# The rotary step in a buffer of its own, identity transposes in TensorE's foreseen gaps, and new order tables

## The diff under test

The rotary step now works in `turned`, a view of `hl` as plain floats, and `tmp` has three tiles and serves the softplus alone. The products go into the four tiles of `hl`; the high part is written to tiles 2 and 3, the low part over tiles 0 and 1. VectorE's first product of a rotation waits for the stores of the rotation before; ScalarE's `hi` no longer does. `SCRATCH` and `scratch_free` are gone; `dt` waits only for the `delta` before it. `plan()` notes, for each TensorE task that takes a bank, the time between the moment at which TensorE and the bank are both free and the task's foreseen start, and a count of transposes of the identity is worked out from half of that time at 0.11 us each. TensorE issues them into the task's own bank after the wait for the bank and ahead of the wait for the task's inputs. `y_out` lies elsewhere in SBUF. Some 60 numbers in the order tables are new.

```diff
 WEIGHT = {'pe': {...
-        'xproj': 9.9,
-        'ct': 2.7,
+        'xproj': 13.9,
+        'ct': 0.1,
...
-        't': 1.3,
+        't': -2.2,
...
-        'rz': 0.5,
-        'wo': 0,
+        'rz': -4.9,
+        'wo': 5.9,
...
-         'wtot': 4.7,
+         'wtot': 14.5,
...
-          'xc': 6.7,
-          'hscale': -2.1,
+          'xc': -4.2,
+          'hscale': -9.2,
...
-        'wload': -0.2,
+        'wload': 7.6,
...
   'rot': [-159.0, -151.4, -144.8, -131.0, 10.4, 13.4, 20.4, 23.4],
-  'hi': [-149.8, -130.6, 14.8, 24.8],
-  'lo': [-146.0, -129.8, 16.2, 26.2],
+  'hi': [-153.1, -133.9, 11.5, 21.5],
+  'lo': [-142.7, -126.5, 19.5, 29.5],
...
+FILL, FILL_US = 0.5, 0.11
...
     elif kind == "rot":
         b, n, half = a
         yield "pe", 3.5, [act("ln1b", b, LT - 1), sp("wload", CHUNK_OF[kind, b, n])]
-        yield "dve", 1.4, [pe(*item)] + ([dve("rot", b, n, 0)] if half else [])
+        yield "dve", 1.4, [pe(*item)] + ([dve("rot", b, n, 0)] if half else [sp("lo", *divmod(4 * b + n - 1, 4))] if b or n else [])
...
     elif kind == "hi":
-        yield "act", 1.1, [pool("rot", b, n, 1)] + ([sp("lo", *divmod(i - 1, 4))] if i else [])
+        yield "act", 1.1, [pool("rot", *a, 1)]
...
-        if engine == "pe" and (item[0] == "dt" or item[0] == "rot" and item[3] == 0) and scratch:
+        if engine == "pe" and item[0] == "dt" and scratch:
             if scratch[-1] not in over:
                 return None
             at = max(at, over[scratch[-1]])
...
+        if (engine, item) in last_use:
+            room, n = bank()
+            fill[item] = int(FILL * max(0.0, at - max(room, free[engine])) / FILL_US)
+            place[item] = n, held[n][-1] if held[n] else None
+            held[n].append(last_use[engine, item])
...
-        tmp = sb("tmp", [P, 4, L])
+        tmp = sb("tmp", [P, 3, L])
         hl = sb("hl", [P, 4, L], F32R)
+        turned = hl[:].bitcast(F32)
...
# SyncE, lo
-                        sp.dma_start(heads, hl[:, part, :].bitcast(F32)).then_inc(hl_stored, 16)
+                        sp.dma_start(heads, turned[:, (part + 2) % 4, :]).then_inc(hl_stored, 16)
# GpSimd, rot and lo
-                    nc.gpsimd.tensor_tensor(tmp[:, 0, :], tmp[:, 0, :], tmp[:, 3, :], ALU.subtract)
-                    nc.gpsimd.tensor_tensor(tmp[:, 1, :], tmp[:, 1, :], tmp[:, 2, :], ALU.add).then_inc(rot_done, 1)
+                    nc.gpsimd.tensor_tensor(turned[:, 0, :], turned[:, 0, :], turned[:, 3, :], ALU.subtract)
+                    nc.gpsimd.tensor_tensor(turned[:, 1, :], turned[:, 1, :], turned[:, 2, :], ALU.add).then_inc(rot_done, 1)
...
-                    nc.gpsimd.tensor_tensor(hl[:, 2:4, :], tmp[:, 0:2, :], hl[:, 0:2, :].bitcast(F32), ALU.subtract)\
+                    nc.gpsimd.tensor_tensor(hl[:, 0:2, :], turned[:, 0:2, :], turned[:, 2:4, :], ALU.subtract)\
                         .then_inc(lo_ready, 1)
# ScalarE, dt and hi
-                    scratch_free(act, ("dt", b, et))
+                    if b or et:
+                        delta_made(act, *divmod(ET * b + et - 1, ET))
...
-                    if i:
-                        act.wait_ge(hl_stored, 64 * i)
-                    nc.scalar.activation(hl[:, 0:2, :], tmp[:, 0:2, :], ACT.Copy).then_inc(hi_ready, 1)
+                    nc.scalar.activation(hl[:, 2:4, :], turned[:, 0:2, :], ACT.Copy).then_inc(hi_ready, 1)
# TensorE
+            def stand_by(*item):
+                bank_free(*item)
+                for _ in range(FILLS[item]):
+                    nc.tensor.transpose(bank(*item)[:, 0:P], ident[:], ident[:])
+
             for kind, *a in ORDER["pe"]:
...
+                if first or kind not in W_KINDS:
+                    stand_by(kind, *a)
...
# VectorE, first half of rot
-                    scratch_free(dve, (kind, b, n))
+                    if b or n:
+                        dve.wait_ge(hl_stored, 64 * (4 * b + n))
                     dve.wait_ge(m_full, task + 1)
-                    own.done(v.tensor_tensor(tmp[:, 0, :], src, cos[:], ALU.mult))
-                    v.tensor_tensor(tmp[:, 2, :], src, sin[:], ALU.mult).then_inc(m_free["dve"], 1)
+                    own.done(v.tensor_tensor(turned[:, 0, :], src, cos[:], ALU.mult))
+                    v.tensor_tensor(turned[:, 2, :], src, sin[:], ALU.mult).then_inc(m_free["dve"], 1)
```

More of the change, by code:

```diff
@@ L121 @@
         's': 0.8,
-        't': 1.3,
+        't': -2.2,
         'pv': 1.3,
-        'rz': 0.5,
-        'wo': 0,
+        'rz': -4.9,
+        'wo': 5.9,
         'ht': -1.1,
         'gt': 2.3,
-        'wtot': 13.3,
-        'xt': 0,
+        'wtot': 13.2,
+        'xt': -1.8,
         'fc': 0,
         'ht_ffn': 0.5,
-        'proj': 13.2},
+        'proj': 14.3},
  'act': {'carry': -3.3,
[L134 to L140, removed]
+         'exp': 0.1,
+         'skip': 2.0,
+         'ht': -0.0,
+         'ln1b': 5.9,
+         'inproj': 2.7,
+         'silu': 3.6,
+         'xproj': -12.7,
          'ct': -7.4,
@@ L143 @@
          'hi': 0,
-         'v': 0.3,
-         'e': 0,
+         'v': 0.9,
+         'e': -0.8,
          't': 1.7,
@@ L148 @@
          'rz': 0,
-         'gate': 0.3,
+         'gate': 0.8,
          'xt': -2.2,
          'ht_ffn': 4.6,
-         'fc': 0,
+         'fc': 3.5,
          'wsum': 0,
@@ L156 @@
          'ht': -0.3,
-         'ln1a': 0.1,
+         'ln1a': -2.9,
          'ln1b': 7.7,
-         'inproj': 1.7,
+         'inproj': 3.1,
          'delta': 0,
-         'rot': 12.2,
+         'rot': 11.1,
          's': -0.8,
-         'rz': 0,
-         'pv': 2.8,
+         'rz': -0.6,
+         'pv': 5.8,
          'wo': 0.0,
@@ L175 @@
          'fc': 8.1,
-         'hstat': 1.1,
-         'hn': 1.5,
+         'hstat': 2.0,
+         'hn': 2.4,
          'hscale': -13.2,
          'hq': -4.6,
-         'proj': 6.9},
+         'proj': 5.6},
  'pool': {'delta': 0,
@@ L186 @@
           'ln1a': 0,
-          'ln2a': -4.2,
+          'ln2a': -3.8,
           'xa': 4.3,
-          'xc': 6.7,
-          'hscale': -2.1,
+          'xc': -4.2,
+          'hscale': -9.2,
           'hstat': 0},
@@ L197 @@
         'bcload': 0.2,
-        'stack': 0,
+        'stack': -0.5,
         'resid': 0,
         'x2store': 0.1,
-        'fwload': 1.3,
+        'fwload': 1.6,
         'fxload': 0,
@@ L205 @@
 STATE = {'exp': [-3, 3], 'dbu': [-19.1, -2.9], 'scan': [0, 6], 'ht': [7.6, 8.8, 10, 11.2]}
-LAST_STATE = {'exp': [-4, -1], 'dbu': [-8.0, -5.0], 'scan': [0.9, 3], 'carry': [3.0, 6.0], 'ht': [4.6, 5.8]}
+LAST_STATE = {'exp': [-4.8, -1.8], 'dbu': [-8.0, -5.0], 'scan': [0.9, 3], 'carry': [3.0, 6.0], 'ht': [4.6, 5.8]}
 LAST_ROWS = [-40, -34, -28, -22, -16, -10, -4, 2, 8, 14, 20, 26, 32, 38, 44, 50, 56, 62, 68, 74, 80, 86, 92, 98, 104, 110, 116,
@@ L286 @@
   'xproj': [-144],
-  'ct': [-139.8],
+  'ct': [-130.2],
   'bcload': [-40, -28, -16, -4, 8, 20, 32, 44, 56, 68, 80, 92, 104, 116, 128, 140],
@@ L293 @@
 ATTN_END = [{'resid': [1.5], 'wo': [4, 6, 8, 10], 'ln2a': [15], 'ln2b': [18]},
[1 row of a table removed]
[1 row of a table added]
  {'resid': [1.5], 'wo': [10.3, 12.3, 14.3, 16.3], 'ln2a': [15], 'ln2b': [18]},
  {'resid': [1.5], 'wo': [5.1, 7.1, 8.9, 9.3], 'ln2a': [15.5], 'ln2b': [18]}]
-SSM_END = [{'gate': [23, 25.5, 28, 30.5],
+SSM_END = [{'gate': [23.3, 25.8, 28.3, 30.8],
   'gt': [24, 26.5, 29, 31.5],
@@ L301 @@
   'x2store': [37.5, 39.5, 41.5, 43.5]},
- {'gate': [23, 25.5, 28, 30.5],
+ {'gate': [18.0, 20.5, 23.0, 30.5],
   'gt': [23.8, 26.3, 29, 31.5],
@@ L318 @@
  'xa': [-27.2],
- 'xc': [-17.4],
+ 'xc': [-17.1],
  'xt': [-1.6],
@@ L329 @@
 FIRST_TILE = {'xa': [-13], 'xc': [-7.3]}
-PACE = {'slot': 18.0, 'ffn': 597.2, 'tile': 15, 'tail': 835.2, 'tail_step': 6.4, 'tail_load': -20}
+PACE = {'slot': 18.0, 'ffn': 597.2, 'tile': 15, 'tail': 835.2, 'tail_step': 6.4, 'tail_load': -19.6}
 def schedule():
@@ L476, in follows @@
     elif kind == "hi":
-        b, n = a
-        i = 4 * b + n
-        yield "act", 1.1, [pool("rot", b, n, 1)] + ([sp("lo", *divmod(i - 1, 4))] if i else [])
+        yield "act", 1.1, [pool("rot", *a, 1)]
     elif kind == "lo":
@@ L659, in plan @@
     over = {}
-    turns, place = [], {}
+    turns, place, fill = [], {}, {}
     held = [[("dve", ("scan", PIECES - 1))] if n in DA_BANKS else [] for n in range(8)]
@@ L712, in plan @@
         out[engine].append(item)
+        if (engine, item) in last_use:
[3 more added lines that the diff above has]
+            held[n].append(last_use[engine, item])
+            if item[0] in ("xt", "ht_ffn"):
+                for who in ("act", "dve") if turns else ():
+                    before[who, item] = before[who, item] + [(who, turns[-1])]
+                turns.append(item)
         if engine == "sp":
@@ L722, in plan @@
             over[engine, item] = at + us + 0.2
[L723 to L736, removed]
+        if engine == "pe" and item[0] == "dt":
+            scratch.append((delta_by(item[1]), ("delta", *item[1:])))
+    return out, place, fill
```

(13 more changed lines are left out.)

## What the kernel has to compute

```python
x = x + attn(layernorm(x), w_qkv, w_o)                 # x: 4 x 512 x 512, 16 heads of 32, rotary, causal softmax
x = x + ssm(ctx_1024, layernorm(x), in_proj_w, ...)    # ctx: 4 x 512 x 256, selective scan with 16 states
x = x + ffn(layernorm(x), w_fc, w_proj)                # 512 -> 2048 -> 512, ternary weights, quantized activations

# attn: rotary on q and k
x1, x2 = x[..., :16], x[..., 16:]
concatenate([x1 * c - x2 * s, x2 * c + x1 * s])
# ssm
u = silu(conv(in_proj_w @ hidden) + conv_b)            # then x_dbl = x_proj_w @ u
delta = softplus(dt_proj_w @ dt_lo + dt_proj_b)
state = state * exp(delta * A) + (delta * u) * B_t     # 512 steps in sequence, 16 states
y = (sum(state * C_t) + D * u) * silu(z)
```

## Baseline

| what | value |
|---|---|
| time, median of 3 runs | 1167.27 us (1163.96 to 1167.78) |
| the profiled execution's own time | 1165.5 us |
| its span in the profile | 1163.7 us |
| TensorE matmuls busy | 987.3 us, 85% |
| VectorE busy | 956.9 us, 82% |
| ScalarE busy | 808.1 us, 69% |
| GpSimd busy | 623.8 us, 54% |
| granted TensorE clock, mean | 0.921 |
| chain that ended last, by engine | PE 48%, DVE 21%, issue 11%, POOL 9%, ACT 8% |

### One profiled run, no edit

The page is one execution under the profiler, slowest core; times in us unless marked ns, Lnnn a source line. Parts: engine busy times, 40 slices in busy tenths (PEclk is TensorE's granted clock), DMA queues, the critical chain, the costliest instruction groups (busy, mean ns, idle before and its releaser), DMA issues.

```text
span 1163.7 us, 18250 instructions
## 1 busy us (share of the span) xinstructions
PE 987.3 (85%) x5652; PEld 737.4 (63%) x5652; DVE 956.9 (82%) x1351; ACT 808.1 (69%) x1539; POOL 623.8 (54%) x509
## 2 busy tenths in 40 slices
PE   6857988789988999788999877586698889889997
PEld 3335765557755677655568656464577777778875
DVE  6458699884689976897997899899999999999654
ACT  5534787765488666798776998746988878884432
POOL 1257367764336667546665762476655555554411
PEclk8878989899989999889999986688898999899999
DMA  6215552444325653333464361430111110000000
GB/s 204 95 37 168 186 163 84 132 129 155 106 84 167 198 164 109 101 106 121 129 197 157 95 220 50 154 119 14 49 49 36 32 34 22 33 19 10 19 19 19
DMA packets 59358, 115.87 MB, mean 100 GB/s; under 512 B 8880, under 2 KB 13232, under 8 KB 58240
## 3 DMA queue, kind: packets, MB, share of 16 engines
q1 hardware_dynamic: 59264, 114.70, 31.4%
HBM read 90.42 MB, written 24.25 MB: 99 GB/s over the span
## 4 chain that ended last, share of the span: by engine, by line
PE 48%; DVE 21%; issue 11%; POOL 9%; ACT 8%; DMA 1%; SPq 1%; DVEq 0%; POOLq 0%; ACTq 0%
PE ps L1642 9%; PE ps L1710 6%; DVE hb L1804 5%; PE ps L1723 5%; PE ps L1784 5%; PE ps L1656 4%; PE ps L1682 4%; DVE y_acc L1826 4%; POOL hb L1253 3%; PE ps L1695 3%; PE ps L1774 3%; PE ps L1764 2%; DVE m_col L1900 2%; DVE fh L2030 2%; PE ps L1668 2%
## 5 line engine op out<-in xcount | busy, mean ns | idle before, releaser
L1253 POOL TENSOR_TENSOR hb<-du,b_bc 128x1024 f32<-128x1024 f32 (+1 forms) x160 | 313.4, 1978 | 175.0 <-PE ps L1710 174.2
L1804 DVE TENSOR_TENSOR_SCAN hb<-ps,hb 128x1024 f32<-128x1024 f32 (+1 forms) x128 | 257.7, 2015 | 31.2 <-ACT ps L1382 21.8
L1382 ACT ACTIVATE ps<-delta,a_neg 128x511 f32<-128x511 f32 (+2 forms) x320 | 180.0, 598 | 76.3 <-DVE hb L1804 69.1
L1710 PE MATMUL ps<-ident,hb 128*128 128x128 f32 x1088 | 169.6, 299 | 49.1 <-DVE hb L1804 20.3
L1826 DVE SCALAR_TENSOR_TENSOR y_acc<-ps,ct,y_acc 128x512 f32<-128x512 f32 x256 | 182.6, 742 | 29.2 <-PE ps L1710 28.2
L1710 PEld LDWEIGHTS ps<-ident,hb 128*128 128x128 f32 x1088 | 135.2, 153 | 80.2 <-issue 42.2
L1493 ACT ACTIVATE p_q<-ps,m_col 128x512 f32<-128x512 f32 (+3 forms) x256 | 131.4, 526 | 27.7 <-DVE m_col L1900 24.9
L1642 PE MATMUL ps<-xn_t,w_ring 128*128 128x512 f32 x256 | 124.4, 632 | 3.7 <-DVE tmp L1881 1.8
L1682 PE MATMUL ps<-ident,p_q 128*128 128x128 f32 x640 | 97.6, 298 | 22.7 <-ACT p_q L1493 17.9
L1509 ACT ACTIVATE p_t<-ps 128x512 f32<-128x512 f32 x160 | 87.8, 597 | 40.2 <-PE ps L1682 39.6
L1774 PE MATMUL ps<-t_fc,xq_hi 128*128 128x512 f32 x256 | 106.4, 416 | 10.0 <-DVE xq_lo L2015 6.5
(11 more groups left out here) (147 smaller groups left out, 1953.2 us busy)
## 6 DMA issues: line engine op xcount, KB each, us to landing
w_ring<-in_w_attn SPq DMA_DIRECT2D x32, 512.0 KB, 3.8
qk_d<-hl SPq DMA_DIRECT2D x64, 256.0 KB
q_st<-qk_d SPq DMA_DIRECT2D x128, 128.0 KB, 2.7
b_bc<-bc_d SPq DMA_DIRECT2D x48, 256.0 KB, 3.5
k_st<-qk_d SPq DMA_DIRECT2D x64, 128.0 KB, 2.7
k_st<-qk_d SPq DMA_DIRECT2D x128, 64.0 KB, 2.3
x_in<-in_x SPq DMA_DIRECT2D x16, 256.0 KB, 3.1
raw_fc<-in_w_fc SPq DMA_DIRECT2D x4, 1024.0 KB, 7.9
```

Source lines behind the costliest of these rows:

```text
L1253: nc.gpsimd.tensor_tensor(piece_of(e, hi, lo).rearrange("p (a n) -> p a n", a=2), du[b % 2][:, 2 * h:2 * h + 2, lo:hi], b_bc[:, i % BC_RIN ...
L1382: ins = nc.scalar.activation(factors(j, hi, lo)[:, (hi - lo) * m + start:(hi - lo) * (m + 1)], delta[b % 2][:, et, lo + start:hi], ACT.Exp ...
L1710: mm = nc.tensor.transpose(bank(kind, *a)[:, P * et:P * et + P], piece_of(2 * r + et // 2, hi, lo)[:, at:at + P], ident[:])
L1804: v.tensor_tensor_scan(h, d, h, 0.0, ALU.mult, ALU.add).then_inc(scan_done, 1)
```

## Timing with the edit

Run time went down by 1.6%.

The changed kernel took 1148.43 us (median of 4 runs, 1145.85 to 1150.0) against 1165.62 us before (4 runs): 17.2 us less between the medians. The ratio of the two over all their runs is put at 0.9835, with a 95% interval from 0.9807 to 0.9862.

The account below looks back on a forecast made before the run. The prediction saw no single engine as the bound: TensorE was busy 85%, VectorE 82%, and the chain passes between them. It took 7 us (start) and 10 us (clock) from 1167 us: 1150 us, range 1133 to 1167.

Parts of the forecast that it names:

- the sum: Whole kernel: 1167 less 7 for the start and 10 for the clock gives 1150 us.
- The start: First softplus and scan 8 to 10 us sooner, second rotation possibly earlier; 7 us counted for the kernel.
- the wait that was named: First softplus on ScalarE held by the first rotation's low part, in the shared scratch from 45.7 to 48.0 us.
- 7 us as what survives: Part of the earlier start left in the kernel's time, as TensorE has slack in the first 120 us.
- The new order tables I count as nothing: Changed order tables of the plan: no effect on the kernel's time.
- The new wait: VectorE's first product of a rotation waits for the previous store, up to 6.8 us against the gain.
- a mean clock near 0.95: TensorE's clock up from 0.921: about 70 us less at half clock, saving TensorE 28 us.
- 48% share of the chain: TensorE's part of the chain: keeps 13 us of the 28 us saved by the clock.
- Transposes in the way: Fillers on TensorE delaying work that came before its foreseen time: about 3 us lost.
- way to a slower kernel: Half-clock fillers fill whole gaps, clock hardly rises, TensorE late: about 1176 us; slower by over 0.3%: chance 0.11.
- a forecast of 10: Clock gain from fillers on TensorE: 13 us kept less about 3 us of delays, 10 us.

## Looking back

### Why the sum held, and which of its steps did not

The kernel became 17.2 us faster, for two causes that add up. The rotation's own buffer together with the order tables made for it is worth 11.4 us: without the identity transposes the changed kernel took 1155.8 us, where the kernel before took 1167.2 us in the same comparison. The transposes are worth 7.4 us on top (1155.8 to 1148.4 us) and 8.8 us when they are all that is added to the kernel before (1167.2 to 1158.4 us). That the two parts make 18.8 us and not 17.2 us is the difference of 1.6 us between two timings of the kernel before.

**The start came sooner, but not by the wait that was named.** The prediction said that the first softplus step waits for the rotation to leave the shared scratch, that it could start 8 to 10 us sooner with a buffer of its own, and the second rotation too. Their times came true: the softplus went from 49.5 to 41.1 us, the low part of the second rotation from 88.2 to 75.6 us, the first scan from 64.4 to 57.6 us, the first scores from 107.3 to 95.1 us. The cause did not. Before, the scratch was free at 48.0 us, and ScalarE went from other work through a table load (48.2 to 49.5 us) into the softplus without a pause, so its own order held it. With the new buffer under exactly the orders of before, the softplus started at 48.0 us and the first scores at 107.8 us: almost nothing was gained. With the new buffer, the old tables and orders planned anew, they were at 41.0 and 98.5 us. The buffer only allows the early start; the order makes it. The prediction forecast 7 us as what survives. Without transposes the changed kernel's first scores are 11.5 us ahead of before (107.3 - 95.8 us), its last scores 11.4 us (737.6 - 726.2 us), its feed-forward part 6.5 us (796.4 - 789.9 us) and its end 10.2 us (spans of 1163.7 and 1153.5 us).

**"The new order tables I count as nothing" was the step that failed most.** With the new buffer and the old tables the kernel took 1183.2 us, 16.0 us more than before; with the old buffer and the new tables 1182.7 us, 13.2 us more; only the two together gave 1155.8 us. With the new buffer, the tables are worth 27.4 us (1183.2 - 1155.8). Other waits change the orders that the planner makes throughout: with the old tables and the new buffer, 638 of TensorE's 990 places hold another task than before.

**The new wait was mis-sized.** The prediction set VectorE's wait for the previous rotation's stores against the gain at "up to 6.8 us", one store. Where every engine keeps the order of before and only the code of the buffer is new, VectorE waits 53.2 us in nine places and the kernel takes 1215.2 us, 45.7 us more than before. In the changed kernel the wait is 0.3 us, because the planner reckons with it. So the term was nearly nothing as built, and would have been about six times the forecast gain of 7 us had the order stood still.

**The clock rose by more and paid less.** The prediction expected a mean clock near 0.95 and 28 us less work for TensorE, of which 13 us would count by its 48% share of the chain. The clock rose to 0.966. Before, (1 - 0.921) x 2 x 1163.7 = 184 us of the span were at half clock; after, 78 us; without the transposes, at 0.926, 171 us. Without transposes TensorE's matmuls are running for 984.9 us. With them, its own matmuls, counted by themselves, are running for 954.5 us, of which 12.3 us overlap transposes in the record; so the higher clock saved it 30 to 43 us. The kernel gained 7.4 us between the medians, 9.8 us between the two profiled executions: a quarter to a third of the saving in the same pair of executions.

Where it was gained can be read from the same tasks with and without transposes. In the first 120 us the clock rose from 0.90 to 0.96 and the first scores came 0.7 us sooner (95.1 and not 95.8 us). The last scores came 4.5 us sooner, the feed-forward part began 6.4 us sooner, after a stretch in which the clock rose most (0.78 to 0.93 from 720 to 840 us), and its last matmuls from the input to the hidden layer began 6.7 us sooner (1114.3 and not 1121.0 us). The remaining 3.1 us came behind these, in the last 30 us of the span, where the clock was 1.00 with the transposes and 0.88 without. So the saving reached the kernel between the first scores and the feed-forward part and at the very end, and hardly elsewhere. One share of the chain for the whole span, 48%, is no price for the clock.

**Transposes in the way** were put at 3 us. The prediction's way to a slower kernel was that they take twice as long at half clock, hardly raise the clock and make TensorE late. They did start 0.213 us apart at half speed against 0.109 us at full speed, but the clock rose and the kernel became faster. What they cost isn't settled. In the changed kernel they moved the first scan from 55.4 to 57.6 us, and nothing of that is left at the first scores; added alone to the kernel before, they put the first scores 3.4 us later (110.7 against 107.3 us). In the trace of the changed kernel the 497 transposes run in 53 groups. Behind 38 of these, with 281 transposes and 37 us, the task's own matmuls follow without a pause, so its inputs may have been there earlier. How much of the saved 30 to 43 us was given back there, and how much was saved where nothing waited for TensorE, no run separates.

TensorE's clock was recorded in these traces at two levels alone, full and half speed (granted 1.00 and 0.50). It was low where TensorE often paused, but its busy share doesn't set it: in the kernel before, 42.0 of 60 us busy went with 0.76 (720 to 780 us) and 39.2 of 60 us with 0.89 (780 to 840 us). The Trainium skill says in "TensorE: Matmul & The Clock Gate", Part 1, that throttled is the default state and that activity releases it. The trace agrees, since transposes whose result nobody reads raised the mean clock from 0.926 to 0.966. The Trainium skill also puts the penalty, in the section "Terms" of the same page, at the throttled time times one minus the granted ratio. By that rule, as an estimate, 93 us less at half clock (171 - 78) would give back 46.5 us. The 30 to 43 us of TensorE time measured lie somewhat below it, and the kernel's 7.4 us far below.

So the total hit in part by luck: the start and its tables gave 11.4 us for a forecast of 7, through orders that the forecast had left out, and the transposes 7.4 us for a forecast of 10.

**Still open:** what in the old tables costs 16 us with the new buffer. The loss arises between the first scores (8.8 us ahead of before) and the last (17.0 us behind), but no single task was isolated. That half of the foreseen gap is the best amount of transposes wasn't tried either.

### What to carry to other kernels

Where a planner or a hand-made order fixes every engine's sequence, a change of buffers and the order are one change: judge them by their time together (11.4 us less here, against 16.0 and 13.2 us more for each alone). Look for the wait that moved to another engine with a fixed order; here it cost 0.3 us where the plan knew of it and 53.2 us where it didn't. Before you say that a shared buffer holds an instruction up, look at what its own engine did just before: here a table load, without a pause. Price a higher TensorE clock stage by stage, by what waits for TensorE there, and not by its share of the whole chain; here 30 to 43 us of its time came with 7.4 us of the kernel's. Matmuls into a bank that is about to be overwritten, in half of each foreseen gap, were a gain on all three plans tried (7.4, 8.8 and 9.4 us).

### What the runs showed of the hardware

Identity transposes run back to back at about the pace of the useful ones: 14 in 1.69 us (0.12 us each) right behind 16 useful ones in 1.91 us (0.12 us each), late in the changed kernel. The first two groups of them there, by the timeline of TensorE (start us, us, line, count):

```profile
5.63 5.45 PE L1574 MATMUL ps<-ident 128*128 128x128 f32 x33 [5.63 <-DMA small<-in_small]
```

```profile
18.99 3.33 PE L1574 MATMUL ps<-ident 128*128 128x128 f32 x29
```

29 in 3.33 us are 0.115 us each, beside the 0.11 us that the plan takes. The 33 of the first group are at two paces: they start 0.213 us apart until about 9 us and 0.109 us apart from then on, which is half and full speed. No other matmul had run on TensorE by then, so transposes of the identity alone brought the clock up. The sixteen matmuls that project the first batch's context, which follow this group, take 7.03 us, and 9.28 us in the kernel without transposes:

```profile
12.12 7.03 PE L1596 MATMUL ps<-ctx_in,in_w 128*128 128x512 f32 x16
```

```profile
8.20 9.28 PE L1596 MATMUL ps<-ctx_in,in_w 128*128 128x512 f32 x16
```

The transposes delay their start by 3.92 us and their end by 1.67 us (19.15 against 17.48 us): the higher clock was paid for in time here. In the kernel without transposes these matmuls began at half speed themselves, as the loads of their weights show, 0.34 us each until 11.74 us and 0.19 us from 12.60 us on:

```profile
11.74 0.34 PEld L1596 LDWEIGHTS ps<-ctx_in,in_w 128*128 128x128 f32 x1 [0.52 <-issue]
12.60 0.19 PEld L1596 LDWEIGHTS ps<-ctx_in,in_w 128*128 128x128 f32 x1 [0.52 <-issue]
```

The profile's granted clock for the first 60 us, 1.00 with the transposes and 0.95 without, doesn't show this: its first record is at 9.0 us in the one and at 12.6 us in the other, and the time before counts as full speed. At the start of these kernels the duration of equal instructions tells the clock, and the clock column doesn't.
